# Reordering every engine's program in an 8-core gated cross-attention and two-expert block kernel

## The chip, the cores and the metric

The kernel runs on all 8 cores of one Trainium2 chip. Each core computes 256 of the 2048 tokens, and no core waits for another. The metric is the device time of the slowest core in microseconds (us): 85.6 us before the change, the median of 3 runs (85.51 to 85.64).

## The reference, cut to what matters

There are 32 sequences of 64 tokens, with 256 features of `x` and 128 features of a context `c`. Two layers follow each other. Layer 0 attends to the context within a sequence, gates the result and normalizes:

```
mem   = c @ W_mem.T
attn  = softmax(x @ mem.T / 16)
mc    = attn @ mem
gate  = sigmoid([x, mc] @ W_gate.T + b_gate)
x     = rmsnorm(x + gate * mc) * norm_w
```

Layer 1 has two experts, v and l. A mask picks one of them for each token:

```
h   = rms_norm(x) * ln_in
q, k, v = where(mask, h @ v_qkv, h @ l_qkv)          # 16 heads of 16
x  += where(mask, a @ v_dense, a @ l_dense)          # a = causal softmax attention with rotary positions
cq  = (rms_norm(x) * ln_cross) @ cq_w                # 16 heads of 8
ck, cv = split(c @ ckv_w)
x  += softmax_attention(cq, ck, cv) @ cdense_w
m   = rms_norm(x) * ln_mlp
x  += where(mask, mlp_v(m), mlp_l(m))                # silu(m @ gate) * (m @ up) @ down, 688 inner features
```

## The kernel before, in words

A core's 256 tokens are NT = 2 tiles of 128 tokens, so a tile holds two sequences. Nearly every step is a function of the tile `t`; the names below carry it as their first argument. All of PSUM is in use: each tile owns four banks, SC(t, 0), SC(t, 1), G(t) and H(t).

**Order.** There is no planner at run time. Each engine's program is one hand-written list of calls at the end of its block: SyncE's loads from L263, ScalarE's list from L475, VectorE's from L778, GpSimd's from L891, TensorE's from L1286. Every engine takes its list strictly in order, and each call waits on semaphores for its inputs. A call whose input is late therefore holds up all calls behind it on its engine.

**Weights.** Large weights are used as a high and a low float32r part, so a product of two split operands is three TensorE products. `chunks` (L179) lists 15 loads: 0 to 3 are the qkv weights, 4 the dense weights, 5 to 10 gate and up, 11 to 14 down. They go through `stage`, a ring of RING = 5 slots. `load_chunk(n)` (L257) waits for the low part of chunk n - 5 before it loads chunk n. `split_chunk` (ScalarE, L295) or `split_hi` (VectorE, L569) makes the high part, and `split_lo` (VectorE L574, GpSimd L844) the low part.

**Layer 0.** `q0_product` (TensorE) needs `xw`, the first load. ScalarE's `q0_out` copies it, `scores0` multiplies, VectorE's `softmax0_and_picks` (L602) and ScalarE's `exp0` make the probabilities, `probs0_t` turns them, `p0_t_out` copies them, `attend0` and `am_out(t)` give the attended context, `context_gate(t)` adds the context's part to the gate sums that `gate_x(t, k)` and `gate_bias(t)` opened in G(t), and ScalarE's `gate(t)` takes the tanh. VectorE's `fuse(t)` (L647) gives the fused tile, which `fused_t(t)` turns. `x_tok`, `wmt` and `ctx_tok` are transposes of inputs. `positions` (VectorE, L633) and `trig_product` prepare the rotary tables.

**Attention.** `split_ft(t)` on ScalarE and VectorE write the high and low part of the turned tile. `qkv_high`, `qkv_low` and `qkv_values` are the products, `rotary(t, part)` and `k_out(t)` run on VectorE, `keys_t` and `queries_t` on TensorE, `values_out(t)`, `fill_vblk(t)` (L409, four copies) and `q_out(t)` on ScalarE. `scores(t)`, `highest(t, k, c)` (the row maximum), `less_top` (its subtraction), `probs` (the exponential on ScalarE), `probs_t`, `probs_t_out`, `values` and `context` form a softmax attention; k is 0 for the causal and 1 for the cross attention, and c counts the two halves of a tile's heads. `dense(t)` and `add_dense(t)` close the attention; `cross_input_t`, `cross_q`, `cross_scores`, then `cross_context_t`, `cross_dense` and `add_cross` make the cross attention. The mean squares (`squares_*`, ScalarE) go to GpSimd's `root(n, t)` for the power of -1/2.

**Last stage.** `mi_high`, `mlp_input_t`, `mi_high_out` and `mi_low_out` prepare the last stage's input; `gate_up(t, j)`, `turn_h(t, j)` and `down(t)` are its products. `first_warm`, `warm_start`, `warm_gate`, `warm_probs` and `warm_norm` multiply zeros: they keep TensorE busy and compute nothing.

Of the kernel before, what the change touches and what calls it, by code (L numbers as in the profile page):

```python
# [49 lines left out]
def build_program(nc, a, out):  # L50
    with ExitStack() as ctx:
# [63 lines left out]
        b_row = sb("b_row", [1, D])  # L115
# [140 lines left out]
        def _(sp):  # L256
# [34 lines left out]
        def _(act):  # L291
# [207 lines left out]
            split_chunk(4)  # L499
            squares_g(1)  # L500
            trig_scale(0)
            residual(0)
            split_chunk(5)
            values_out(0)
            trig_scale(1)
            fill_vblk(0)
            q_out(0)
            split_chunk(6)
            split_chunk(8)
# [6 lines left out]
            probs_t_out(0, 0, 1)  # L516
            fill_vblk(1)
            probs(1, 0, 0)
            probs(1, 0, 1)
            ctx_t_out(0)  # L520
            ck_blocks()
            probs_t_out(1, 0, 0)
            split_chunk(10)
            probs_t_out(1, 0, 1)
            squares_x2(0)
            x2_t_out(0)
            split_chunk(9)
            cq_out(0)
            ctx_t_out(1)
            split_chunk(13)  # L530
            probs(0, 1, 0)
            probs(0, 1, 1)
            probs_t_out(0, 1, 0)
            x2_t_out(1)
            probs_t_out(0, 1, 1)
            cq_out(1)
            squares_x2(1)
            split_chunk(7)
            cctx_t_out(0)
            probs(1, 1, 0)  # L540
            probs(1, 1, 1)
            squares_x3(0)
            probs_t_out(1, 1, 0)
            probs_t_out(1, 1, 1)
            mi_high(0)
            split_chunk(14)
            mi_high_out(0)
            cctx_t_out(1)
            split_chunk(11)
            tanh_part(0, 0)  # L550
            squares_x3(1)
            mi_high(1)
            tanh_part(0, 1)
            split_h(0, 0)
            mi_high_out(1)
            tanh_part(0, 2)
            split_chunk(12)
            split_h(0, 1)
            tanh_part(1, 0)
            split_h(0, 2)  # L560
            tanh_part(1, 1)
# [6 lines left out]
        def _(dve):  # L568
# [211 lines left out]
            ones_in_blocks()  # L780
            positions()
# [11 lines left out]
            split_lo(3)  # L793
            split_ft(0)
# [3 lines left out]
            k_out(0)  # L798
            rotary(1, 1)
            rotary(1, 0)  # L800
            highest(0, 0, 0)
            highest(0, 0, 1)
            k_out(1)
# [3 lines left out]
            ctx_t_low(0)  # L807
            cv_blocks()
            add_dense(0)
            context(1, 0)  # L810
            ctx_t_low(1)
            highest(0, 1, 0)
            highest(0, 1, 1)
            add_dense(1)
            context(0, 1)
            highest(1, 1, 0)
            highest(1, 1, 1)
            add_cross(0)
            x3_weigh(0)
            mi_low(0)  # L820
            context(1, 1)
            mi_low_out(0)
            add_cross(1)
            x3_weigh(1)
            mlp(0, 0)
            mi_low(1)
            mi_low_out(1)
            mlp(0, 1)
            h_low(0, 0)
            mlp(0, 2)  # L830
            h_low(0, 1)
            h_low(0, 2)
            mlp(1, 0)
            mlp(1, 1)
            h_low(1, 0)
# [7 lines left out]
        def _(pool):  # L843
# [53 lines left out]
            root(0, 1)  # L897
            cross_q_weights()
            root_both(1)
            split_lo(5)  # L900
            split_lo(4)
            split_lo(6)
            split_lo(8)
            root(2, 0)
            split_lo(9)
            split_lo(10)
            split_lo(13)
            root(2, 1)
            split_lo(7)
            root(3, 0)  # L910
            split_lo(14)
            split_lo(11)
            root(3, 1)
            split_lo(12)

        @block.tensor
        def _(pe):
# [21 lines left out]
            def warm_start():  # L939
                idle_product(H(0))  # L940
# [348 lines left out]
            warm_start()  # L1289
            q0_product()  # L1290
            wmt()
            ctx_tok()
# [28 lines left out]
            qkv_high(1, 0)  # L1321
            qkv_high(0, 1)
# [5 lines left out]
            queries_t(0)  # L1328
            qkv_values(1)
            mask(0)  # L1330
# [18 lines left out]
            probs_t(1, 0, 1)  # L1349
            values(1, 0, 0)  # L1350
            cross_input_t(0)
            values(1, 0, 1)
            warm_probs(1, 0)
            cross_q(0)
            context_t(1)
            cross_scores(0)
            dense(1)
            less_top(0, 1, 0)
            less_top(0, 1, 1)
            probs_t(0, 1, 0)  # L1360
            cross_input_t(1)
            probs_t(0, 1, 1)
            values(0, 1, 0)
            cross_q(1)
            values(0, 1, 1)
            cross_scores(1)
            warm_probs(0, 1)
            cross_context_t(0)
            less_top(1, 1, 0)
            cross_dense(0)  # L1370
            less_top(1, 1, 1)
            probs_t(1, 1, 0)
            probs_t(1, 1, 1)
            warm_norm()
            values(1, 1, 0)
            values(1, 1, 1)
            mlp_input_t(0)
            warm_norm()
            warm_norm()
            cross_context_t(1)  # L1380
            gate_up(0, 0)
            cross_dense(1)
            gate_up(0, 1)
            turn_h(0, 0)
            mlp_input_t(1)
            gate_up(0, 2)
            turn_h(0, 1)
            gate_up(1, 0)
# [89 lines left out]
```

## Time and profile before

| | before |
|---|---|
| time, median of 3 runs | 85.6 us |
| time of the profiled execution | 85.7 us |
| span of its slowest core (core 1) | 83.9 us |
| spans of the eight cores | 82.7 (core 3) to 83.9 us |
| TensorE products, busy | 78.3 us, 93% of the span |
| VectorE / ScalarE / GpSimd busy | 43.1 / 47.4 / 31.0 us |
| loads and stores | 8.61 MB |

The profile shows one execution on its slowest core. The span runs from the first to the last instruction; 1.8 us of the profiled execution's time lie around it. Busy time of TensorE includes the products of zeros, and the ends of its instructions are modelled, so the distance between the starts of two rows says more of what a step costs than a row's own duration. In a row of the timeline, equal instructions that follow each other are merged; "x4" is their number, and a bracket at the end is idle time of the engine before it and what ended it. A float32 product is two instructions in the records.

### The profile page before, as it was taken

Reading aid. Unit: us, or ns where it says so; the run is one execution under the profiler, and the core shown is the slowest. Engines: PE = TensorE matmul, PEld = TensorE weight load, DVE = VectorE, ACT = ScalarE, POOL = GpSimd, SP = SyncE. Lnnn points to the kernel's source line nnn. Section 1 sums busy time; section 2 is a strip of 40 time slices with the busy share of each in tenths; the row PEclk is TensorE's granted clock in tenths of the full one; section 3 lists DMA queues with packets and bytes.
Section 4 is the critical chain, followed back from the end, with each engine's and each line's share of the span. In section 5 each row is a group of like instructions: output and inputs, shape, how many; then the busy total and the mean of one; then the engine's idle time right before and its main releaser. Section 6 shows DMA issues by size and latency. Waiting matters only on the chain.

```text
span 83.9 us, 1632 instructions; the slowest of 8 cores (82.7 to 83.9 us)
## 1 busy us (share of the span) xinstructions
PE 78.3 (93%) x618; PEld 62.9 (75%) x618; DVE 43.1 (51%) x117; ACT 47.4 (56%) x117; POOL 31.0 (37%) x33
## 2 busy tenths in 40 slices
PE   4999999999999999999979979999999999999960
PEld 4977766778979668887558757888898679866850
DVE  1102768799698836384581373806385135402520
ACT  6007846999887797899729779824526303201000
POOL 4600000056999993002894285666104700000000
PEclk9999999999999999999999999999999999999999
DMA  2898999596871392810040001600000000000101
GB/s 21 286 161 263 308 328 331 180 266 203 207 258 47 54 279 40 301 53 0 0 100 33 0 0 10 240 8 0 0 0 0 0 0 0 8 0 0 55 8 63
DMA packets 3321, 8.61 MB, mean 103 GB/s; under 512 B 369, under 2 KB 882, under 8 KB 3314
## 3 DMA queue, kind: packets, MB, share of 16 engines
q1 hardware_dynamic: 3314, 8.52, 34.8%
q8 instruction: 5, 0.08, 0.4%
q14 instruction: 2, 0.02, 0.1%
HBM read 8.25 MB, written 0.26 MB: 101 GB/s over the span
## 4 chain that ended last, share of the span: by engine, by line
PE 87%; DVE 4%; ACT 4%; issue 1%; DVEq 0%
PE ps L919 78%; PE ps L1155 4%; ACT sm L425 2%; DVE top L696 2%; PE ps L1250 1%; PE ps L1199 1%; PE ps L1181 1%; PE ps L1009 1%; DVE inv L704 1%; DVE ctx_n L708 1%; ACT sm L293 1%; DVE y L584 1%; ACT vblk L308 0%; ACT w_l L293 0%; DVE cctx_n L708 0%
## 5 line engine op out<-in xcount | busy, mean ns | idle before, releaser
L848 POOL TENSOR_TENSOR gu_lo<-stage,gu_hi 128x1024 fp32r<-128x1024 f32 (+1 forms) x6 | 12.8, 2143 | 0.8 <-ACT gu_hi L293 0.8
L852 POOL TENSOR_TENSOR rms<-mean_sq,minus_half 128x1 f32<-128x1 f32 x6 | 3.8, 639 | 20.2 <-ACT kblk L308 9.9
L848 POOL TENSOR_TENSOR down_lo<-stage,down_hi 128x512 fp32r<-128x512 f32 (+1 forms) x4 | 7.3, 1831 | 7.4 <-ACT down_hi L293 7.4
L919 PE MATMUL ps<-gu_hi,t_hi 128*128 128x512 f32 (+1 forms) x24 | 9.5, 396 | 0.0
L919 PE MATMUL ps<-gu_lo,t_hi 128*128 128x512 f32 (+1 forms) x24 | 8.9, 372 | 0.0
L919 PE MATMUL ps<-idle 128*128 128x256 f32 x31 | 7.4, 377 | 1.2 <-DVE idle L587 1.2
L468 ACT ACTIVATE h<-ps 128x256 f32<-128x256 f32 (+1 forms) x6 | 2.2, 362 | 9.5 <-PE ps L919 9.5
L919 PEld LDWEIGHTS ps<-idle 128*128 128x128 f32 x31 | 5.7, 256 | 2.1 <-DVE idle L587 1.2
L581 DVE TENSOR_TENSOR h_lo<-ps,h_hi 128x256 fp32r<-128x256 f32 x6 | 2.5, 422 | 6.7 <-ACT h_hi L293 6.7
L919 PE MATMUL ps<-gu_hi,t_lo 128*128 128x512 f32 (+1 forms) x24 | 6.0, 371 | 0.0
L919 PE MATMUL ps<-down_hi,h_hi 128*128 128x256 f32 (+3 forms) x18 | 6.0, 352 | 0.0
L696 DVE TENSOR_REDUCE top<-ps 128x8 fp32r<-128x512 f32 x8 | 5.1, 685 | 1.5 <-PE ps L919 1.5
L1155 PE MATMUL ps<-ident,sm 128*128 128x128 f32 x32 | 5.1, 281 | 0.8 <-ACT sm L425 0.6
L293 ACT ACTIVATE gu_hi<-stage 128x1024 fp32r<-128x1024 f32 (+1 forms) x6 | 5.8, 974 | 0.0
L919 PE MATMUL ps<-qkv_hi,t_hi 128*128 128x512 f32 (+1 forms) x16 | 5.6, 352 | 0.0
L919 PE MATMUL ps<-down_hi,h_lo 128*128 128x256 f32 (+3 forms) x18 | 5.5, 318 | 0.0
L919 PE MATMUL ps<-down_lo,h_hi 128*128 128x256 f32 (+3 forms) x18 | 5.4, 318 | 0.0
L919 PE MATMUL ps<-qkv_lo,t_hi 128*128 128x512 f32 (+1 forms) x16 | 5.4, 339 | 0.0
L919 PEld LDWEIGHTS ps<-gu_hi,t_hi 128*128 128x128 f32 x24 | 4.5, 188 | 0.9 <-issue 0.2
L293 ACT ACTIVATE sm<-ps 128x512 f32<-128x512 f32 x8 | 4.7, 601 | 0.8 <-PE ps L1155 0.6
L293 ACT ACTIVATE h_hi<-ps 128x256 fp32r<-128x256 f32 x6 | 2.3, 381 | 4.8 <-PE ps L919 4.7
L919 PEld LDWEIGHTS ps<-gu_lo,t_hi 128*128 128x128 f32 x24 | 4.5, 188 | 0.6
(180 smaller groups left out, 186.7 us busy)
## 6 DMA issues: line engine op xcount, KB each, us to landing
stage<-in_w_gu SPq DMA_DIRECT2D x4, 512.0 KB, 6.3
stage<-in_w_qkv SPq DMA_DIRECT2D x4, 384.0 KB, 8.1
stage<-in_w_down SPq DMA_DIRECT2D x2, 512.0 KB, 4.6
stage<-in_w_gu SPq DMA_DIRECT2D x2, 352.0 KB, 4.5
stage<-in_w_dense SPq DMA_DIRECT2D x1, 512.0 KB, 9.3
w_late<-in_w_late SPq DMA_DIRECT2D x1, 512.0 KB, 9.7
xw<-in_xw SPq DMA_DIRECT2D x1, 384.0 KB, 3.9
gxf<-in_gxf SPq DMA_DIRECT2D x1, 313.0 KB, 6.1
```

The lines of the kernel that those rows point to most:

```text
L293: return act.activation(out_, in_, ACT.Copy, scale=scale)
L425: act.activation(sm[:, t, c, :].rearrange("p (j n) -> p j n", j=2), half_banks(t, c), ACT.Exp, scale=float(HD) ** -0.5 if k == 0 else rms[ ...
L468: act.activation(h_part(t, j), ps[:, part_bank(t, j), 0:PARTS[j]], ACT.Tanh, scale=0.5).then_inc(th_r, 1)
L581: return dve.tensor_tensor(out_, full, f32(hi_part), ALU.subtract)
L584: return dve.scalar_tensor_tensor(out=out_, in0=in0, scalar=factor, in1=in1, op0=ALU.mult, op1=ALU.add)
L696: dve.tensor_reduce(top[:, t, c, :].rearrange("p (j g) -> p j g", j=2), half_banks(t, c).rearrange("p j (g s) -> p j g s", s=S), AX_X, ALU ...
L704: dve.reciprocal(inv[:, t, :, :], pv[:, :, 2 * width:block_]).then_inc(inv_r[k], 1)
L708: last = dve.tensor_tensor(to[:, :, e, :], pv[:, :, e * width:(e + 1) * width], inv[:, t, :, e:e + 1].to_broadcast([P, PAIRS, width]), ALU ...
L848: pool.tensor_tensor(lo, stage[0:rows, n % RING, 0:cols], f32(hi), ALU.subtract).then_inc(w_lo_r[n % RING], 1)
L852: pool.tensor_tensor(rms[:, n, t:t + 1], mean_sq[:, n, t:t + 1], minus_half[:, :], ALU.pow).then_inc(rms_r[n], 1)
L919: return pe.matmul(o, lhs, rhs, start=start, stop=stop, skip_group_check=True)
L1155: last = pe.transpose(ps[:, SC(t, c), i * P:(i + 1) * P], sm[:, t, c, i * P:(i + 1) * P], ident[:, :])
```

## The change

Only the order of calls is changed, in the lists of all five engines. No call is added or removed, and no instruction inside a call differs. The same idle products are there, some at other places. In short:

- SyncE: `w_gate_m` and `b_row` are loaded ahead of `gxf`; chunk 0 ahead of 1; chunks 5 and 7 ahead of 4 and of `w_late`, though 5 and 7 wait for a free slot; the late chunks in the order 6, 10, 8, 9, 14, 12, 13, 11.
- TensorE: transposes of `x` and `W_mem` ahead of `q0_product`; `scores0` and `gm_product` ahead of all `gate_x`; `trig_product` behind `context_gate`; `scores(1)` between the two `less_top` of tile 0, and the two tiles' steps interleaved from there; both `values(1, 0, c)` ahead of `dense(0)`; `cross_dense(1)` ahead of `gate_up(0, 0)`.
- ScalarE: `split_chunk(1)` and `split_chunk(2)` behind both `gate`; `fill_vblk(1)`, `q_out(1)` and `split_chunk(7)` ahead of `probs(0, 0, 0)`.
- VectorE: `positions` behind the softmax of layer 0; `split_lo(1)` behind `fuse(1)`, both `weigh` later; `ones_in_blocks` behind `k_out(0)`.
- GpSimd: low parts of the chunks in the order 5, 4, 7, 9, 10, 6, 8, 13, 14, 12, 11, with the roots placed between them.

The diff, cut to its core:

```diff
             sp.dma_start(c_t[:, :], a["c_t"]).then_inc(c_in, 16)
+            sp.dma_start(w_gate_m, a["w_gate_m"]).then_inc(gate_m_in, 16)
+            sp.dma_start(b_row[:, :], a["b_gate"]).then_inc(b_in, 16)
             sp.dma_start(gxf[:, :], a["gxf"]).then_inc(gxf_in, 16)
-            sp.dma_start(b_row[:, :], a["b_gate"]).then_inc(b_in, 16)
-            sp.dma_start(w_gate_m, a["w_gate_m"]).then_inc(gate_m_in, 16)
+            load_chunk(0)
             load_chunk(1)
-            load_chunk(0)
             load_chunk(2)
             load_chunk(3)
             sp.dma_start(norm0[:, :], a["norm0"]).then_inc(norm0_in, 16)
+            load_chunk(5)
             load_chunk(4)
+            load_chunk(7)
             sp.dma_start(w_late[:, :], a["w_late"]).then_inc(late_in, 16)
-            load_chunk(5)
             load_chunk(6)
+            load_chunk(10)
             load_chunk(8)
-            load_chunk(7)
             load_chunk(9)
-            load_chunk(10)
+            load_chunk(14)
+            load_chunk(12)
             load_chunk(13)
             load_chunk(11)
-            load_chunk(14)
-            load_chunk(12)
...
             act.preload_act_table(ACT.Exp)
+            wmt_out()
             q0_out()
-            wmt_out()
+            mask_tables()
             c_tok_out(0)
-            c_tok_out(1)
-            mask_tables()
             bias_high()
             exp0()
             gm_out()
+            c_tok_out(1)
             p0_t_out()
+            am_out(0)
+            am_out(1)
+            diagonals(0)
+            diagonals(1)
+            gate(0)
+            gate(1)
             split_chunk(1)
-            am_out(0)
-            diagonals(0)
-            trig_out()
-            am_out(1)
-            gate(0)
-            diagonals(1)
-            gate(1)
             split_chunk(2)
-            squares_f(0)
             split_ft(0)
             split_ft(1)
+            squares_f(0)
+            trig_out()
             squares_g(0)
             squares_f(1)
+            trig_scale(0)
+            squares_g(1)
+            values_out(0)
+            residual(0)
+            fill_vblk(0)
+            trig_scale(1)
+            split_chunk(5)
+            q_out(0)
             split_chunk(4)
...
             values_out(1)
+            fill_vblk(1)
             q_out(1)
+            split_chunk(7)
             probs(0, 0, 0)
             probs(0, 0, 1)
             probs_t_out(0, 0, 0)
+            probs(1, 0, 0)
+            probs_t_out(0, 0, 1)
+            probs(1, 0, 1)
+            probs_t_out(1, 0, 0)
             residual(1)
...
             softmax0_and_picks()
             bias_low()
+            positions()
             split_hi(0)
-            split_lo(1)
             split_lo(0)
             fuse(0)
             fuse(1)
+            split_lo(1)
+            split_hi(3)
             split_lo(2)
-            split_hi(3)
+            split_lo(3)
             weigh(0)
+            split_ft(0)
             weigh(1)
...
             warm_start()
             warm_start()
-            warm_start()
+            x_tok(0)
+            x_tok(1)
+            wmt()
             q0_product()
-            wmt()
-            ctx_tok()
             warm_start()
             warm_start()
             warm_start()
             warm_start()
+            warm_start()
+            ctx_tok()
+            scores0()
+            gm_product()
+            gate_x(0, 0)
+            gate_x(0, 1)
             gate_x(1, 0)
-            gate_x(0, 0)
-            scores0()
-            x_tok(0)
-            x_tok(1)
+            probs0_t()
             gate_x(1, 1)
-            gate_x(0, 1)
-            gm_product()
-            probs0_t()
-            gate_bias(0)
             attend0()
             gate_bias(1)
-            trig_product()
+            gate_bias(0)
             context_gate(0)
             context_gate(1)
-            warm_gate()
+            trig_product()
...
             scores(0)
+            keys_t(1)
+            queries_t(1)
             mask(1)
-            queries_t(1)
             less_top(0, 0, 0)
-            keys_t(1)
+            scores(1)
             less_top(0, 0, 1)
             probs_t(0, 0, 0)
-            scores(1)
+            less_top(1, 0, 0)
             probs_t(0, 0, 1)
+            less_top(1, 0, 1)
             values(0, 0, 0)
-            less_top(1, 0, 0)
+            probs_t(1, 0, 0)
             values(0, 0, 1)
-            less_top(1, 0, 1)
-            ctx_kv()
+            probs_t(1, 0, 1)
+            values(1, 0, 0)
             context_t(0)
-            probs_t(1, 0, 0)
+            values(1, 0, 1)
             dense(0)
```

## Rows read from the trace of the kernel before

**Rows 1.** The page's parts 1 and 4: engine or shares of the span.

```profile
PE 78.3 (93%) x618; PEld 62.9 (75%) x618; DVE 43.1 (51%) x117; ACT 47.4 (56%) x117; POOL 31.0 (37%) x33
PE 87%; DVE 4%; ACT 4%; issue 1%; DVEq 0%
```

**Rows 2.** The list of cores: span and mean granted clock of core 1.

```profile
core 1: 83.9 us, clock 1.000
```

**Rows 3.** Timeline of TensorE, start: start us, us, engine, line, operation, names, shapes.

```profile
4.66 2.07 PE L919 MATMUL ps<-xw 128*128 128x256 f32 x4
6.53 0.54 PE L995 MATMUL ps<-ident,xw 128*128 128x128 f32 x2
...
7.75 1.13 PE L919 MATMUL ps<-gxf,xw 128*128 128x256 f32 x4
8.81 0.45 PE L919 MATMUL ps<-c_t,q 128*64 128x64 f32 x8
...
12.22 0.67 PE L919 MATMUL ps<-p,c_tok 64*128 64x64 f32 x8
...
13.58 1.98 PE L919 MATMUL ps<-w_l,am 128*128 128x512 f32 x4
...
17.78 0.54 PE L919 MATMUL ps<-qkv_hi,t_hi 128*128 128x512 f32 x1
```

**Rows 4.** The same timeline of core 3: q0_product.

```profile
4.54 1.32 PE L919 MATMUL ps<-xw 128*128 128x256 f32 x4
```

**Rows 5.** Timeline of ScalarE, start.

```profile
7.39 1.12 ACT L293 ACTIVATE c_tok<-ps 64x128 f32<-64x128 f32 x4
8.54 0.31 ACT L293 ACTIVATE ident_r<-ident 128x128 fp32r<-128x128 f32 x1
...
9.96 0.31 ACT L328 ACTIVATE p<-p 128x128 f32<-128x128 f32 x1
...
14.74 0.38 ACT L376 ACTIVATE f<-ps 128x256 f32<-128x256 f32 x1 [0.69 <-PE ps L919]
```

**Rows 6.** Timeline of VectorE, around the fuse.

```profile
12.93 1.83 DVE L578 TENSOR_TENSOR qkv_lo<-stage,qkv_hi 128x768 fp32r<-128x768 f32 x2 [1.02 <-ACT qkv_hi L293]
15.16 0.42 DVE L651 SCALAR_TENSOR_TENSOR f<-f,ps 128x256 f32<-128x256 f32 x1 [0.40 <-ACT f L376]
```

**Rows 7.** Groups of ScalarE by shape: busy us, mean ns of one, idle before.

```profile
L293 ACT ACTIVATE gu_hi<-stage 128x1024 fp32r<-128x1024 f32 x4 | 4.1, 1050 | 0.0
...
L293 ACT ACTIVATE vblk<-v_tok 64x128 f32<-64x128 f32 x8 | 2.5, 307 | 0.1
```

**Rows 8.** Timeline of ScalarE, values_out(0) and the first exponentials.

```profile
23.28 0.47 ACT L293 ACTIVATE v_tok<-ps,rms 128x256 f32<-128x256 f32 x1 [0.61 <-PE ps L919]
...
29.40 1.20 ACT L425 ACTIVATE sm<-ps 128x512 f32<-128x512 f32 x2 [0.24 <-PE ps L919]
```

**Rows 9.** Timeline of TensorE, from the first attention to the last stage.

```profile
33.09 0.66 PE L919 MATMUL ps<-vblk,sm 128*64 128x34 f32 x16
...
35.83 0.47 PE L919 MATMUL ps<-dense_hi,ctx_hi 128*128 128x512 f32 x1
...
49.11 0.60 PE L919 MATMUL ps<-w_late,cctx_t 128*128 128x256 f32 x2
...
53.84 0.51 PE L919 MATMUL ps<-gu_hi,t_hi 128*128 128x512 f32 x1
...
56.76 0.59 PE L919 MATMUL ps<-w_late,cctx_t 128*128 128x256 f32 x2
```

**Rows 10.** The last piece of the chain that ended last.

```profile
81.27 0.48 DVE y L584
```

**Rows 11.** Timeline of GpSimd: the dense weights' low part.

```profile
25.11 2.39 POOL L848 TENSOR_TENSOR dense_lo<-stage,dense_hi 128x1024 fp32r<-128x1024 f32 x1
```

**Rows 12.** DMA issues: KB each, median us to landing.

```profile
stage<-in_w_gu SPq DMA_DIRECT2D x4, 512.0 KB, 6.3
...
stage<-in_w_gu SPq DMA_DIRECT2D x2, 352.0 KB, 4.5
```

More of the change, by code:

```diff
@@ L514, in _ @@
             probs_t_out(0, 0, 0)
+            probs(1, 0, 0)
+            probs_t_out(0, 0, 1)
+            probs(1, 0, 1)
+            probs_t_out(1, 0, 0)
             residual(1)
[L516 to L519, printed above, removed]
+            probs_t_out(1, 0, 1)
             ctx_t_out(0)
-            ck_blocks()
-            probs_t_out(1, 0, 0)
             split_chunk(10)
-            probs_t_out(1, 0, 1)
+            split_chunk(9)
+            split_chunk(6)
+            ctx_t_out(1)
             squares_x2(0)
             x2_t_out(0)
-            split_chunk(9)
+            ck_blocks()
             cq_out(0)
-            ctx_t_out(1)
-            split_chunk(13)
+            split_chunk(8)
+            squares_x2(1)
+            x2_t_out(1)
             probs(0, 1, 0)
+            cq_out(1)
             probs(0, 1, 1)
             probs_t_out(0, 1, 0)
-            x2_t_out(1)
             probs_t_out(0, 1, 1)
[L536 to L539, printed above, removed]
             probs(1, 1, 0)
             probs(1, 1, 1)
-            squares_x3(0)
+            cctx_t_out(0)
             probs_t_out(1, 1, 0)
             probs_t_out(1, 1, 1)
+            squares_x3(0)
             mi_high(0)
-            split_chunk(14)
+            cctx_t_out(1)
             mi_high_out(0)
-            cctx_t_out(1)
-            split_chunk(11)
-            tanh_part(0, 0)
             squares_x3(1)
             mi_high(1)
+            split_chunk(14)
+            mi_high_out(1)
+            split_chunk(13)
+            tanh_part(0, 0)
             tanh_part(0, 1)
+            split_chunk(12)
+            tanh_part(0, 2)
+            split_chunk(11)
+            tanh_part(1, 0)
             split_h(0, 0)
-            mi_high_out(1)
-            tanh_part(0, 2)
-            split_chunk(12)
+            tanh_part(1, 1)
             split_h(0, 1)
-            tanh_part(1, 0)
             split_h(0, 2)
-            tanh_part(1, 1)
             split_h(1, 0)
@@ L798, in _ @@
             k_out(0)
+            ones_in_blocks()
             rotary(1, 1)
@@ L801, in _ @@
             highest(0, 0, 0)
+            k_out(1)
             highest(0, 0, 1)
-            k_out(1)
             highest(1, 0, 0)
@@ L896, in _ @@
             root_both(0)
-            root(0, 1)
-            cross_q_weights()
             root_both(1)
             split_lo(5)
+            cross_q_weights()
+            root(0, 1)
             split_lo(4)
+            split_lo(7)
+            split_lo(9)
+            root(2, 0)
+            root(2, 1)
+            split_lo(10)
             split_lo(6)
+            root(3, 0)
             split_lo(8)
-            root(2, 0)
-            split_lo(9)
-            split_lo(10)
+            root(3, 1)
             split_lo(13)
-            root(2, 1)
-            split_lo(7)
-            root(3, 0)
             split_lo(14)
+            split_lo(12)
             split_lo(11)
-            root(3, 1)
-            split_lo(12)
         @block.tensor
@@ L1321, in _ @@
             qkv_high(1, 0)
+            warm_gate()
             qkv_high(0, 1)
@@ L1342, in _ @@
             values(0, 0, 1)
-            less_top(1, 0, 1)
-            ctx_kv()
+            probs_t(1, 0, 1)
+            values(1, 0, 0)
             context_t(0)
-            probs_t(1, 0, 0)
+            values(1, 0, 1)
             dense(0)
             warm_probs(1, 0)
-            probs_t(1, 0, 1)
-            values(1, 0, 0)
+            warm_probs(1, 0)
+            context_t(1)
+            ctx_kv()
             cross_input_t(0)
-            values(1, 0, 1)
-            warm_probs(1, 0)
+            dense(1)
@@ L1354, in _ @@
             cross_q(0)
-            context_t(1)
             cross_scores(0)
-            dense(1)
+            cross_input_t(1)
             less_top(0, 1, 0)
+            cross_q(1)
             less_top(0, 1, 1)
             probs_t(0, 1, 0)
-            cross_input_t(1)
+            cross_scores(1)
             probs_t(0, 1, 1)
             values(0, 1, 0)
-            cross_q(1)
+            less_top(1, 1, 0)
             values(0, 1, 1)
-            cross_scores(1)
-            warm_probs(0, 1)
+            less_top(1, 1, 1)
@@ L1368, in _ @@
+            warm_norm()
+            probs_t(1, 1, 0)
+            warm_norm()
             cross_context_t(0)
-            less_top(1, 1, 0)
+            probs_t(1, 1, 1)
             cross_dense(0)
[L1371 to L1374, printed above, removed]
             values(1, 1, 0)
             values(1, 1, 1)
+            warm_norm()
+            warm_probs(0, 1)
+            cross_context_t(1)
             mlp_input_t(0)
-            warm_norm()
@@ L1379, in _ @@
-            warm_norm()
-            cross_context_t(1)
+            cross_dense(1)
             gate_up(0, 0)
-            cross_dense(1)
+            mlp_input_t(1)
             gate_up(0, 1)
+            gate_up(0, 2)
+            gate_up(1, 0)
             turn_h(0, 0)
-            mlp_input_t(1)
-            gate_up(0, 2)
+            gate_up(1, 1)
             turn_h(0, 1)
-            gate_up(1, 0)
             turn_h(0, 2)
-            gate_up(1, 1)
             turn_h(1, 0)
             gate_up(1, 2)
+            down(0)
@@ L1393, in _ @@
             turn_h(1, 1)
-            down(0)
             turn_h(1, 2)
```

38 lines of the change are left out of this document (12 added, 26 removed).

## The prediction

> **What bounds the kernel now.** I read the page first, then the cores, then TensorE's timeline from end to end, and last the other engines' timelines wherever TensorE waited. The page: products fill 93% of the span and carry 87% of the chain that ended last [rows 1], so an order can only win where TensorE waits or multiplies zeros. The cores: their spans differ by up to 1.2 us, and all of it arises before `attend0`; from there on the eight timelines run in parallel. TensorE's timeline falls into three parts. Up to 17.78 us [rows 3] it follows the latency of layer 0's softmax. From there to 53.84 us [rows 9] two tiles' attentions alternate, with products of zeros and short waits between them. From 53.84 to the last step at 81.27 us [rows 9, 10] the last stage's products stand back to back, and no order shortens them.
>
> The sum is made against the profiled execution's 85.7 us (span 83.9, 1.8 around it), 0.1 above the median of the runs.
>
> **Front, up to the first qkv product.** Four transposes of `x` and two of `W_mem` now precede `q0_product`. The two at 6.53 take 0.54 us with the end of the last, some 0.2 apart [rows 3]; I count 0.22 for each: 1.3 us. The four q0 products lie 0.47 us apart where they are slow (4.66 to 6.53), and products of the same size 0.26 apart afterwards (7.75 to 8.81) [rows 3]. So q0 starts at 5.9 in place of 4.66; with TensorE speeding up near 6.5, as on this core now, it ends near 7.3, 0.5 later. `scores0` gives that back: it no longer stands behind two `gate_x` (1.06 us) that wait for `gxf`, only behind five products of zeros and two transposes, and starts near 8.0 in place of 8.81 [rows 3]. ScalarE limits next. After `q0_out` (7.65) come the mask tables and `bias_high` (1.42, from 8.54 to 9.96) and one half of the `c_tok` copies (0.57 of 1.12) [rows 5]: `exp0` at 9.65, 0.3 earlier. `positions`, about 1.2 us, leaves VectorE's way and now ends near 12.3, ahead of `split_hi(0)` and `split_lo(0)`, which end at 13.8; `fuse(0)` needs VectorE at 14.5, so both are hidden, and each 0.1 us beyond 0.7 would cost 0.1. Behind `exp0` TensorE no longer has `gm_product` in front of `probs0_t`, and ScalarE no `gm_out` in front of `p0_t_out`: `attend0` at 11.45 in place of 12.22. Then two bias pairs (0.86) and `attend0` (0.6) stand before `context_gate(0)`, in place of 1.36 from 12.22 to 13.58 [rows 3]: it starts at 12.9, 0.65 earlier. `gate(0)` goes from 14.74 [rows 5] to 14.1 and `fuse(0)` from 15.16 [rows 6] to 14.5. The two `split_lo` that took 1.83 us ahead of the fuse [rows 6] are now one ahead and one behind; the latter ends at 17.1, half a microsecond before the product that needs it. First qkv product: 17.2, against 17.78: **-0.6**.
>
> SyncE's queue: `gxf` moves behind 256 KB and lands about 0.9 us later, near 8.6; its first users now stand at 9.1 (VectorE) and 9.4 (TensorE). Chunk 5's wait for `split_lo(0)` (13.8) holds back chunk 4, and chunk 7's wait (18.4) holds back `w_late` and 6. All four land by 26 us and are used from 25 (chunk 5), 26 (4) and 28 us (`w_late`) on: nothing.
>
> **From 17.2 to the first exponential.** TensorE has work throughout; 12 high and low qkv products later, `scores(0)` ends at 27.6, 0.5 earlier than now. ScalarE does not follow. `values_out(0)` starts at 22.75 in place of 23.28 [rows 8]. From there to `probs(0, 0, 0)` stand two `values_out`, `residual(0)`, two `fill_vblk` (four copies of 307 ns each [rows 7]), `trig_scale(1)`, two `q_out` and three chunks (1050 ns each [rows 7], 0.96 from start to start): 7.35 us without a pause. That makes 30.1, against 29.40 [rows 8]: **0.7 later than now**. This is the change's main loss: `fill_vblk(1)` and chunk 7 come ahead of the exponential, where now the former follows it. `scores(1)` would wait for the same list (`q_out(1)`), to 29.1.
>
> **From there to dense(0).** With ScalarE rid of `fill_vblk(1)`, four exponentials and four copies follow each other in 5 us. `values(0, 0, 1)`, now at 33.09 [rows 9], starts at 33.4, and `dense(0)` at 36.0 against 35.83 [rows 9]: **+0.2**. But tile 1's `values`, which now follow `dense(0)`, are then done.
>
> **Cross attention.** `dense(1)` (1.5 us) moves into tile 0's wait for its residual and copy, `ctx_kv` too. Tile 0's first cross subtraction comes 0.15 earlier than now; `cross_scores(1)` and the other subtractions enter its waits, and `cross_dense(0)`, now at 49.11 [rows 9], comes at 49.05: **0**. Tile 1 is about 2 us ahead: its last probabilities are copied by 50.1.
>
> **To the last stage.** So `mlp_input_t(0)` is no longer behind `values(1, 1, c)`. Square, root and scaling take 50.15 to 51.8, the turned input is copied at 53.0, and `gate_up(0, 0)` starts at 53.05 against 53.84: **-0.8**. `cross_dense(1)`, which stands between two `gate_up` at 56.76 [rows 9] and takes about 0.4 with its switch, goes into a wait: **-0.4**. The low parts of 8, 13, 14, 12 and 11 follow GpSimd's `root(3, 0)`; chunk 8 is ready at 53.1 and needed at 57, chunk 11 at 65 and needed at 70: nothing. The five late reorderings of `turn_h`, `tanh_part` and `h_low` have their inputs at least 0.3 us ahead: nothing, with +0.3 as their bound.
>
> Sum: -0.8 - 0.4 = -1.2 us; 85.7 becomes 84.5, and on the median **84.4**. Switching TensorE between kinds of products costs 0.1 to 0.2 each, and I took the longer spacing of the rows; at the shorter one, ten switches in the middle part give another 0.7, which is the lower end, 83.6. Longer ones give 84.9.
>
> **Rivals.** *The clock comes late* (25%). The granted clock reads 1.000 [rows 2], yet q0's products stand at the spacing of the 1.2 GHz level, and later ones at that of 2.4 GHz [rows 3]; on core 3, whose span is the shortest, q0 took 1.32 us in place of 2.07 [rows 4]. So the start of the fast level differs by core, and before it every core had multiplied without a break. The change puts six transposes and a wait of 0.4 us there (one product of zeros fewer). If the transposes do not raise the clock, the slowest core stays slow over q0, five products of zeros and `scores0`: `exp0` at 10.75, TensorE's queue to `probs0_t` at 12.3, `attend0` at 12.95. That is 1.4 later than forecast: 85.8 us, between 85.1 and 86.4. It decides where the rise falls behind 8 us. The Trainium skill, TensorE: Matmul & The Clock Gate, section Part 4: PE-mode transpose, says that transposes do not count as TensorE being busy in the way products do; by that rule this rival holds. No row here shows it, since all transposes of this kernel follow products.
>
> *Chunk 9 is late* (10%, slower). It now waits for the low part of chunk 4, a 2.39 us step [rows 11] that ends at 32.1, and ScalarE takes its high part ahead of `ctx_t_out(1)`. At the 4.5 us of its like [rows 12] it lands at 36.6, when ScalarE reaches it. Each microsecond past 36.8 is a microsecond on both `ctx_t_out(1)` and `dense(1)`; at 6.3 us, what larger chunks take, the cost is 1.7: 86.1 us. Against it: it is alone on the queue then.
>
> *ScalarE takes it all* (8%): the delay of 0.7 at the first exponential stays to the end and meets the gain behind: 85.6 us.
>
> *The short spacing holds* (12%): 83.7 us.
>
> **How the numbers follow.** Forecast 45%, short spacing 12%, late clock 25%, chunk 9 10%, ScalarE 8%. About 0.2% can be told from no change. The late clock is faster in 10 of its 25 parts, the same in 4. Faster: 45 + 12 + 10 = 67%; same: 4 + 7 = 11%; slower: 22%. The range of 83.6 to 86.1 leaves out a few parts at either end; the forecast's own range is 83.9 to 84.9.
>
> **What the profile would show.** q0's products behind the transposes, `scores0` near 8.0, the first qkv product near 17.2; ScalarE without a pause from 22.75 to an exponential near 30.1; `dense(0)` near 36.0; `gate_up(0, 0)` near 53.05; nothing new behind it. q0's spacing shows the clock. A wait of ScalarE for a load near 36 would show chunk 9. The prediction is wrong if the exponential's delay is carried past `dense(0)`, or if `attend0` is not earlier on the slowest core.

## The result and the profile after

The changed kernel takes **89.0 us** (median of 5 runs, 88.5 to 89.1) against 85.6 beside it: ratio 1.036, 95% interval 1.033 to 1.040. The forecast was 84.4, and 89.0 lies outside its range of 83.6 to 86.1 as well. Here and below, ratios, intervals and counts of cores leave out executions in which a whole die ran slower, so a ratio can differ a little from the quotient of the two medians. The profiled execution took 88.8 us with a span of 87.0 (before: 85.7 and 83.9).

The page of after, its busy line and its chain by engine, which answer to [rows 1], and the row of granted clock in 40 slices:

```profile
PE 79.2 (91%) x618; PEld 64.0 (74%) x618; DVE 43.8 (50%) x117; ACT 48.2 (55%) x117; POOL 30.6 (35%) x33
PEclk9999999999999999999999999659999999999999
...
PE 76%; ACT 11%; DVE 6%; issue 3%; POOL 1%; DVEq 0%; ACTq 0%
```

The same 618 products now fill 91% of a longer span, and TensorE carries 76% of the chain in place of 87%. The clock row has a dent at slices 26 and 27, where the last stage begins. The cores of after, with their granted clock:

```profile
core 1: 86.9 us, clock 0.960
...
core 5: 84.7 us, clock 1.000
...
core 7: 87.0 us, clock 0.980
```

Seven cores lie at 0.960 to 0.980. Core 5 keeps the full clock and is 2.3 us shorter than the slowest, yet its 84.7 us are still more than the 83.9 of the slowest core before. So two things add up, and the clock is only one of them. The view of TensorE's waits on core 7 (us in total, times, longest) names the other:

```profile
PE ps L919 <- DVE mi_lo L746: 1.5, 1, 1.5
...
PE ps L919 <- ACT q_t L293: 0.6, 1, 0.6
```

`mi_lo` at L746 is VectorE's `mi_low`, the low part of the last stage's input. VectorE's timeline around it on core 7 of after, then the same step of before (core 1):

```profile
53.00 1.96 DVE L746 SCALAR_TENSOR_TENSOR mi_lo<-f,rms,mi_hi 128x256 fp32r<-128x256 f32 x1 [0.54 <-ACT mi_hi L293]
```

```profile
49.74 0.42 DVE L742 TENSOR_TENSOR res<-ps,res 128x256 f32<-128x256 f32 x1 [0.42 <-PE ps L919]
50.20 0.97 DVE L738 TENSOR_TENSOR f<-res,w_late 128x256 f32<-128x256 f32 x1
52.45 0.48 DVE L746 SCALAR_TENSOR_TENSOR mi_lo<-f,rms,mi_hi 128x256 fp32r<-128x256 f32 x1 [1.28 <-ACT mi_hi L293]
```

The same instruction on the same sizes takes 1.96 us in place of 0.48. GpSimd's timelines, first core 7 of after, then core 1 of before:

```profile
51.81 0.55 POOL L852 TENSOR_TENSOR rms<-mean_sq,minus_half 128x1 f32<-128x1 f32 x1 [3.68 <-ACT vblk L308]
52.33 2.35 POOL L848 TENSOR_TENSOR gu_lo<-stage,gu_hi 128x1024 fp32r<-128x1024 f32 x1
```

```profile
48.54 2.35 POOL L848 TENSOR_TENSOR gu_lo<-stage,gu_hi 128x1024 fp32r<-128x1024 f32 x1 [0.39 <-ACT gu_hi L293]
51.12 0.55 POOL L852 TENSOR_TENSOR rms<-mean_sq,minus_half 128x1 f32<-128x1 f32 x1 [0.23 <-ACT vblk L308]
```

In after, `split_lo(8)` stands right behind `root(3, 0)` and runs from 52.33 to 54.68, over the moment at which `mi_low(0)` is due. `mi_low(0)` ends at 54.96, 0.28 behind GpSimd's instruction. In before the low part of chunk 7 ended at 50.89, ahead of the root. And there the sign already stood, unread: `x3_weigh` at 50.20, VectorE's step at L738, took 0.97 us while that low part ran; in after, with GpSimd idle, it takes 0.43. Its neighbour at L742 ran beside the same low part and took 0.42: it reads one of its two inputs from PSUM (`ps`), while L738 and `mi_low` read both from SBUF. TensorE on core 7 of after:

```profile
53.02 0.50 PE L919 MATMUL ps<-diag,mi_hi 128*128 128x256 f32 x2 [0.17 <-ACT mi_hi L293]
55.02 0.70 PE L919 MATMUL ps<-diag,mi_lo 128*128 128x256 f32 x2 [1.49 <-DVE mi_lo L746]
...
56.79 0.63 PE L919 MATMUL ps<-gu_lo,t_hi 128*128 128x512 f32 x1
57.22 0.63 PE L919 MATMUL ps<-gu_hi,t_hi 128*128 128x512 f32 x1
...
58.77 0.39 PE L919 MATMUL ps<-gu_hi,t_hi 128*128 128x512 f32 x1
59.00 0.39 PE L919 MATMUL ps<-gu_lo,t_hi 128*128 128x512 f32 x1
```

The `gate_up` products stand 0.43 us apart behind the wait and 0.23 apart from 58.77 on. The windows of TensorE on core 7 (length, busy, products, granted clock, DMA share, GB/s) show the level:

```profile
52.00:54.00 2.00, 1.03 (x5) 1.00 0.00 0
54.00:56.00 2.00, 0.98 (x4) 0.79 0.21 20
56.00:58.00 2.00, 2.00 (x6) 0.50 0.94 307
58.00:60.00 2.00, 2.00 (x9) 0.86 0.18 66
```

0.50 is the 1.2 GHz level. It follows three waits of TensorE, of 0.32, 0.17 and 1.49 us, between 52.2 and 55.0.

**The bill, by stages.** The starts of four marks on the slowest core of each profile (before core 1, after core 7; the other two kernels come below and are read on their slowest core at full clock), and the distances between them:

| us | before | after | e1 (core 1) | e11 (core 5) |
|---|---|---|---|---|
| first qkv product | 17.78 | 17.56 | 17.41 | 17.58 |
| from there to `dense(0)` | 18.05 | 19.28 | 19.24 | 18.95 |
| `dense(0)` to `gate_up(0, 0)` | 18.01 | 19.17 | 17.37 | 17.41 |
| `gate_up(0, 0)` to the last step | 27.43 | 28.20 | 27.01 | 27.00 |
| last step | 81.27 | 84.21 | 81.03 | 80.94 |

Core 5 of after, at full clock, has `dense(0)` at 36.23, `gate_up(0, 0)` at 54.98 and the last step at 82.06: 18.75 and 27.08. It waited for `mi_low` for as long as the others (1.48 us). So of core 7's 2.94 us, 1.4 are the wait (18.75 against e1's 17.37) and 1.5 the lower clock (0.4 ahead of `gate_up(0, 0)`, 1.1 behind it). All the rest of the change comes to zero: -0.2 at the front, +1.2 up to `dense(0)`, -0.65 behind it, -0.35 in the last stage.

### The profile page after: what moved, and what is told of

Same layout as the page of the kernel before. It is cut to its first block, busy times and chain, and to the rows that moved or that the text cites. A ratio compares the mean times of both kernels' runs of the same rounds, so it can differ in the third digit from the quotient of the medians.

```text
span 87.0 us, 1632 instructions; the slowest of 8 cores (84.7 to 87.0 us)
## 1 busy us (share of the span) xinstructions
PE 79.2 (91%) x618; PEld 64.0 (74%) x618; DVE 43.8 (50%) x117; ACT 48.2 (55%) x117; POOL 30.6 (35%) x33
## 4 chain that ended last, share of the span: by engine, by line
PE 76%; ACT 11%; DVE 6%; issue 3%; POOL 1%; DVEq 0%; ACTq 0%
PE ps L919 66%; PE ps L1155 5%; ACT vblk L293 3%; DVE mi_lo L746 2%; ACT ckblk L293 2%; PE ps L1250 2%; DVE res L584 1%; ACT dense_hi L293 1%; ACT v_tok L293 1%; PE ps L1009 1%; ACT q_t L293 1%; DVE top L696 1%; ACT sm L425 1%; POOL rms L852 1%; ACT vblk L308 1%
## 5 line engine op out<-in xcount | busy, mean ns | idle before, releaser
L919 PE MATMUL ps<-gu_hi,t_hi 128*128 128x512 f32 (+1 forms) x24 | 10.1, 422 | 0.0
L919 PE MATMUL ps<-gu_lo,t_hi 128*128 128x512 f32 (+1 forms) x24 | 9.4, 392 | 0.0
L919 PEld LDWEIGHTS ps<-gu_hi,t_hi 128*128 128x128 f32 x24 | 5.0, 208 | 0.8
L919 PEld LDWEIGHTS ps<-gu_hi,t_lo 128*128 128x128 f32 x24 | 4.4, 189 | 0.7
```

The costliest lines, as they stand in the source:

```text
L919: return pe.matmul(o, lhs, rhs, start=start, stop=stop, skip_group_check=True)
```

## The experiments

**e1_lo8_early.** The low part of chunk 8 ahead of the root, nothing else.

```diff
             split_lo(6)
+            split_lo(8)
             root(3, 0)
-            split_lo(8)
             root(3, 1)
```

> The changed kernel with one step moved: GpSimd takes the low part of chunk 8 ahead of root(3, 0) instead of right behind it. Theory (the low part, 2.35 us on GpSimd, holds up VectorE's mi_lo(0), TensorE stands idle for 1.5 us and its clock falls): mi_lo(0) takes 0.48 us in place of 1.96, the granted clock is 1.00 on all cores, the time falls by 1.5 us for the wait and 2.0 for the clock, to 85.3 to 85.7 us. Rival A (the clock falls for another reason, such as the many short waits and transposes of the new interleaving): mi_lo(0) is short, but the granted clock is still 0.96 to 0.98 and the time 87.2 to 87.6 us. Rival B (the loss lies ahead, in ScalarE's list before the first exponential): 88 us or more.

Measured: 85.96 us, ratio 1.004 (1.001 to 1.007). Core 1 of this kernel, VectorE:

```profile
52.81 0.48 DVE L746 SCALAR_TENSOR_TENSOR mi_lo<-f,rms,mi_hi 128x256 fp32r<-128x256 f32 x1 [0.53 <-ACT mi_hi L293]
```

Moving one call takes back 3.1 of the 3.4 us. `mi_low` is at 0.48 again, on all eight cores. The time is 0.3 us above the range that the theory gave, and one core of the profiled execution still has a clock of 0.976; e8_warm_gaps below takes that up. The forecast's gain of 1.2 us doesn't appear.

**e2_before_lo7_late.** The converse, on the kernel before.

```diff
-            split_lo(7)
             root(3, 0)
+            split_lo(7)
             split_lo(14)
```

> The kernel before with one step moved: GpSimd takes the low part of chunk 7 (2.35 us) behind root(3, 0) instead of ahead of it, so that it runs when VectorE's mi_lo(0) is due. Theory: mi_lo(0) takes 1.5 us or more in place of 0.48, TensorE waits for it for about 1.3 us, the clock falls on most cores, and the time rises from 85.6 to 88 to 89 us. Rival A (the clock falls for another reason): the time rises by the wait alone, to 86.6 to 87.0 us, with the granted clock at 1.00. Rival B: the time stays at 85.6 us.

Measured: 88.24 us, ratio 1.030 (1.026 to 1.035). VectorE and then GpSimd on core 1 of this kernel, which kept the full clock:

```profile
49.91 0.43 DVE L738 TENSOR_TENSOR f<-res,w_late 128x256 f32<-128x256 f32 x1
52.16 1.83 DVE L746 SCALAR_TENSOR_TENSOR mi_lo<-f,rms,mi_hi 128x256 fp32r<-128x256 f32 x1 [1.82 <-ACT mi_hi L293]
```

```profile
51.35 2.36 POOL L848 TENSOR_TENSOR gu_lo<-stage,gu_hi 128x1024 fp32r<-128x1024 f32 x1
```

The one move makes the kernel before nearly as slow as the whole change does (2.6 of the 3.4 us), with both effects: `mi_low` at 1.83 and six cores at 0.976 to 0.980. TensorE's wait for it is 1.18 us here. `x3_weigh` falls from 0.97 to 0.43 at the same time, as the low part left it.

**e5_dose_704.** A shorter instruction in the same place: `split_lo(8)` ahead, and `split_lo(10)`, of 704 columns in place of 1024, behind `root(3, 0)`.

> The changed kernel with the low part behind root(3, 0) exchanged for a shorter one: chunk 8 (128x1024, 2.35 us) goes ahead of it, chunk 10 (128x704, 1.65 us) stands behind it. Theory (VectorE waits until GpSimd's instruction ends, whatever its length): mi_lo(0) ends 0.7 us sooner, after 1.25 us in place of 1.96. The clock falls on fewer or as many cores, so the time is 0.7 to 1.5 us under the changed kernel's 89.0: 87.3 to 88.3 us. Rival (both engines share the memory at a lower rate, so a shorter step on GpSimd changes VectorE's little): mi_lo(0) still takes 1.7 us or more and the time stays above 88.5 us.

Measured: 88.00 us, ratio 1.027 (1.024 to 1.031). Core 7, VectorE and then GpSimd:

```profile
52.15 1.29 DVE L746 SCALAR_TENSOR_TENSOR mi_lo<-f,rms,mi_hi 128x256 fp32r<-128x256 f32 x1 [0.53 <-ACT mi_hi L293]
```

```profile
51.49 1.68 POOL L848 TENSOR_TENSOR gu_lo<-stage,gu_hi 128x704 fp32r<-128x704 f32 x1
```

`mi_low` ends 0.27 behind GpSimd's end (53.44 against 53.17), as it did in after. GpSimd's instruction is 0.67 shorter, `mi_low` too, as the theory had it. TensorE's wait is 0.82 us, and six cores still have a clock of 0.961 to 0.980.

**e4_memset_there.** e1 with two stores of zeros by GpSimd (`h_hi`, `h_lo`, 1.38 us each) behind `root(3, 0)`. `h` is written anew later.

> As e1_lo8_early (low part of chunk 8 ahead of root(3, 0)), with two fills of 128x1536 each, together about 2.8 us, on GpSimd right behind root(3, 0), where the low part stood. They write tiles that are written again before they are read. They keep GpSimd as busy in SBUF as the low part did, but read nothing from it. Theory, with the sharper form that only GpSimd's reads stand in the way of VectorE's second SBUF input: mi_lo(0) takes 0.48 us and the time is that of e1_lo8_early, 85.3 to 85.7 us. Rival C (any SBUF work of GpSimd stops VectorE): mi_lo(0) takes 1.2 us or more, and the time is 86.5 us or more.

Measured: 86.40 us, ratio 1.007 (1.003 to 1.010). Core 7, GpSimd and then VectorE:

```profile
52.10 1.38 POOL L910 MEMSET h_hi<- 128x1536 f32 x1
53.41 1.38 POOL L911 MEMSET h_lo<- 128x1536 f32 x1
```

```profile
52.79 0.49 DVE L746 SCALAR_TENSOR_TENSOR mi_lo<-f,rms,mi_hi 128x256 fp32r<-128x256 f32 x1 [0.53 <-ACT mi_hi L293]
```

GpSimd is busy over the whole of `mi_low`, and it takes 0.49, and 0.48 or 0.49 on the other cores. So a busy GpSimd is not enough. The low parts read SBUF and the stores only write it; they also differ in operation, which no run separates. The Trainium skill, SBUF — State Buffer, section Who interferes with whom, says that a VectorE instruction with two inputs in SBUF contends with a GpSimd instruction that reads SBUF, and not with one that only writes it. The same page, section SBUF: two separate sides, adds that whichever of the two starts first has the shared ports for its whole instruction. `mi_low` reads `f` and `mi_hi`, both in SBUF. The traces agree: 1.96 beside the low part against 0.48 without it, 0.49 beside the stores, 0.42 for the step at L742 with one input in SBUF, and ends that follow GpSimd's by 0.27 to 0.28.

The time is not what the theory said: 86.40 is above its 85.3 to 85.7 and close to rival C's 86.5. The clock accounts for it. In seven of the nine executions compared one to three cores have 0.974 to 0.980; the other two took 85.56 and 85.69. Why it falls more often here than in e1 is not shown.

**e3_warm_in_wait.** The change with 12 products of zeros between the two halves of `mlp_input_t(0)`, in the wait.

```diff
                 last.then_inc(mit_hi_mm, 1)
+                if t == 0:
+                    keep_warm(12, SC(0, 0))
                 pe.wait_ge(mi_lo_r, t + 1)
```

> The changed kernel with 12 more products of zeros on TensorE between the high and the low part of mlp_input_t(0), which is where it waits for mi_lo(0). The wait stays. Theory: mi_lo(0) still takes 1.96 us, but TensorE is idle for only 0.2 us, its granted clock stays at 1.00 on all cores, and the time falls by the clock's share alone, to 86.7 to 87.2 us. Rival A (the clock falls for another reason): it still falls, and the time stays at 88.5 to 89.1 us.

Measured: 87.42 us, ratio 1.017 (1.012 to 1.023). The core with the lowest clock, and core 5's products:

```profile
core 6: 84.2 us, clock 0.995
```

```profile
53.63 1.59 PE L919 MATMUL ps<-idle 128*128 128x256 f32 x12
55.32 0.51 PE L919 MATMUL ps<-diag,mi_lo 128*128 128x256 f32 x2
```

Every core has 0.995 or more (0.994 at least in the other executions), while `mi_low` still takes 2.00 us. 1.6 us come back: that was the clock's share. The time is 0.2 above the theory's range. Of the 1.5 left over e1 the trace gives 1.4 to the wait: `dense(0)` to `gate_up(0, 0)` takes 18.79 on core 5, against 17.37 in e1.

**e8_warm_gaps.** In e1 the clock still fell on one to three cores in six of ten executions. In the profiled one it fell on core 7, behind waits of 0.32 and 0.17 us among short products:

```profile
51.46 0.33 PE L1211 MATMUL ps<-ident,cctx_n 128*128 128x128 f32 x1 [0.32 <-DVE cctx_n L708]
51.97 0.50 PE L919 MATMUL ps<-diag,mi_hi 128*128 128x256 f32 x2 [0.17 <-ACT mi_hi L293]
...
53.92 0.63 PE L919 MATMUL ps<-gu_lo,t_hi 128*128 128x512 f32 x1
54.35 0.63 PE L919 MATMUL ps<-gu_hi,t_hi 128*128 128x512 f32 x1
```

So e1 with five products of zeros more (`warm_norm`), three ahead of `cross_context_t(1)` and two behind it.

> e1_lo8_early with five more products of zeros in TensorE's last short waits ahead of the last stage: three ahead of cross_context_t(1), two behind it. Theory (what e1_lo8_early still loses is the clock, which falls on some core in most executions while TensorE waits three times there): the granted clock stays at 1.00 on all cores, and the time is that of e1_lo8_early's undisturbed executions, 85.6 to 85.8 us, 0.2 to 0.4 under its median. Rival (the clock falls for what stands ahead of these waits): no change, 85.9 to 86.1 us; or the products lie in the way: above 86.1.

Measured: 85.59 us, ratio 0.999 (0.997 to 1.001), with clocks of 0.994 and more in the profiled execution: 0.4 us under e1, about what the fallen cores had cost it, and as the theory had it. It is no faster than before.

**e7_front_alone.** The kernel before with the change's order up to the first qkv product on all engines. One product of zeros also moves in between the qkv products, as in the change.

> The kernel before with the front of the changed one alone: its order up to the first qkv products on TensorE, up to both split_ft on ScalarE and VectorE, and the first loads up to norm0. Everything behind is the kernel before. Theory: first qkv product near 17.4 us on the slowest core, against 17.78, and as TensorE is filled behind it, the time falls by 0.3 us, to 85.2 to 85.5 us. Rival (the gain ends in ScalarE's and VectorE's lists before the first exponential): 85.6 us. Rival (the clock rises later with transposes ahead of q0): above 85.9 us, with q0's products at the slow spacing on more cores.

Measured: 85.77 us, ratio 0.999 (0.997 to 1.002). TensorE on core 7, the slowest:

```profile
4.77 1.11 PE L1009 MATMUL ps<-ident,xw 128*128 128x128 f32 x4 [0.25 <-DMA xw<-in_xw]
5.68 0.64 PE L995 MATMUL ps<-ident,xw 128*128 128x128 f32 x2
6.11 1.49 PE L919 MATMUL ps<-xw 128*128 128x256 f32 x4
...
17.63 0.53 PE L919 MATMUL ps<-qkv_hi,t_hi 128*128 128x512 f32 x1
```

Six transposes, 0.22 us each, stand between the landing of `xw` and q0 on this core, and its q0 products still begin at the slow spacing. On core 1 `xw` lands 0.1 later, but q0 takes 1.03 us and the first qkv product starts at 17.11. On the eight cores the first qkv product starts at 16.50 to 17.63 here and at 16.56 to 17.78 in before. The mean comes forward by 0.4 us (16.83 against 17.21), the slowest core by 0.15, and the slowest core is the metric. The forecast here, 85.2 to 85.5, missed in a second way too: TensorE is not filled behind the front as before. From the first qkv product to `dense(0)` every core takes 18.27 to 18.34 us, against 18.00 to 18.06, so 0.3 of the gain is lost there. One product of zeros more (0.12) is part of it; the rest is not explained.

**e6_act_list.** e1 with ScalarE's list relieved ahead of the first exponential.

```diff
             values_out(1)
-            fill_vblk(1)
             q_out(1)
-            split_chunk(7)
             probs(0, 0, 0)
...
             probs_t_out(0, 0, 1)
+            fill_vblk(1)
             probs(1, 0, 1)
             probs_t_out(1, 0, 0)
+            split_chunk(7)
             residual(1)
```

> e1_lo8_early with ScalarE's list also changed: fill_vblk(1) behind probs_t_out(0, 0, 1) and split_chunk(7) behind probs_t_out(1, 0, 0), no longer ahead of probs(0, 0, 0). If ScalarE's list sets the start of the first exponential, as the prediction said, that moves from about 30.7 to 29.2 us, and the time falls below that of e1_lo8_early by 0.3 to 0.8 us, to 85.2 to 85.6 us. Rival (the interleaved order of TensorE bounds the stretch anyway, or the moved steps now hold up tile 1 by as much): the exponential moves, but the time stays within 0.2 us of e1_lo8_early, 85.8 to 86.1 us.

Measured: 88.23 us, ratio 1.029 (1.025 to 1.033), 2.3 us above e1. TensorE on core 7:

```profile
34.85 0.66 PE L1155 MATMUL ps<-ident,sm 128*128 128x128 f32 x4 [0.57 <-ACT sm L425]
...
37.30 0.66 PE L919 MATMUL ps<-vblk,sm 128*64 128x34 f32 x16 [0.84 <-ACT sm L293]
...
38.38 0.63 PE L919 MATMUL ps<-dense_lo,ctx_hi 128*128 128x512 f32 x1
38.81 0.63 PE L919 MATMUL ps<-dense_hi,ctx_hi 128*128 128x512 f32 x1
```

The moved calls now stand in front of `probs(1, 0, 1)` and `probs_t_out(1, 0, 1)`. TensorE waits 0.57 and 0.84 us for them, and the clock falls once more: the `dense(0)` products stand 0.43 apart. The first exponential comes 11.72 us behind the first qkv product, against 13.2 in e1, and `dense(0)` 20.34 in place of 19.24. So the theory, that the exponential's start decides, fails, and the time lies outside the rival's range as well.

**e9_list_mended, e10_list_half, e11_list_mended2.** All on e8. The order of e11:

```diff
             q_out(0)
-            split_chunk(4)
             values_out(1)
-            fill_vblk(1)
+            split_chunk(4)
             q_out(1)
-            split_chunk(7)
+            fill_vblk(1)
             probs(0, 0, 0)
...
             probs_t_out(1, 0, 0)
-            residual(1)
+            split_chunk(7)
             probs_t_out(1, 0, 1)
             ctx_t_out(0)
+            residual(1)
```

e9 has `residual(1)` ahead of `split_chunk(7)` there, e10 leaves `split_chunk(7)` ahead of `probs(0, 0, 0)`.

> The kernel e8_warm_gaps with ScalarE's list mended: values_out(1) ahead of split_chunk(4), q_out(1) ahead of fill_vblk(1), split_chunk(7) behind residual(1). Against the kernel with only split_lo(8) early, where from the first qkv product to dense(0) pass 19.26 us and TensorE waits 0.6 us at 29.7 for q_out(1). Theory A (that wait is all that the list costs, because TensorE runs without a pause from there to dense(0)): no wait at scores(1), the first exponential 1.0 to 1.5 us earlier, first qkv product to dense(0) 18.65 us, each later stage 0.6 earlier, so about 0.6 us under e8_warm_gaps: 85.0 us. Theory B (ScalarE is the bound up to dense(0), whatever the order of its list): the same work takes the same time, dense(0) stays at 19.2 behind the first qkv product and the time at 85.6. Theory C (the zero products of e8 cover the last waits only; a new wait of TensorE before dense(0) lowers its clock, as in e6_act_list): 87 to 88 us with granted clocks of 0.98.

> The same, but split_chunk(7) stays ahead of probs(0, 0, 0), as in the change. If the place of q_out(1) behind fill_vblk(1) alone costs the time: 85.0 us, like e9. If the exponential then comes late and takes the wait's place (q_out(1) ends near 28.7 on a core whose first qkv product is at 17.4, then 1.27 us of fill_vblk(1) and 1.0 of chunk 7, so the exponential at 31.0 instead of 30.6): TensorE waits 0.6 to 1 us at probs_t(0, 0, 0), and the time is 85.6 to 86.0 us, with the clock falling where the wait is long.

> e9_list_mended with residual(1) behind ctx_t_out(0), so that split_chunk(7) no longer stands half a microsecond late in front of probs_t_out(1, 0, 1). In e9_list_mended dense(0) came 19.35 us behind the first qkv product on core 7: TensorE had reached context_t(0) 0.47 earlier than with the list of the change, and then waited 0.52 us for probs_t_out(1, 0, 1) at 36.14. Theory A (the wait for q_out(1) was the price of the list, and it can be bought back where ScalarE's pauses hold chunk 7): copy done 0.45 earlier, dense(0) at 18.9 behind the first qkv product, all behind it 0.4 earlier, 85.3 us, ratio 0.995. Theory B (ScalarE is full up to dense(1), so that any order of this list only moves the wait): dense(0) is earlier, but ctx_t_out(1), behind residual(1) and three high parts, makes dense(1) wait 0.3 to 0.5 us, and the time stays at 85.7 us.

Measured: e9 85.74 (ratio 1.000, 0.998 to 1.003), e10 85.92 (1.003, 1.000 to 1.005), e11 **85.34** (0.995, 0.993 to 0.997). The waits in TensorE's timelines ahead of `dense(0)`, of e9 on core 7, of e10 on core 5 and of e11 on core 5:

```profile
36.14 0.66 PE L919 MATMUL ps<-vblk,sm 128*64 128x34 f32 x16 [0.52 <-ACT sm L293]
```

```profile
31.45 0.66 PE L1155 MATMUL ps<-ident,sm 128*128 128x128 f32 x4 [0.82 <-ACT sm L425]
```

```profile
29.43 0.47 PE L919 MATMUL ps<-causal_r,ident_r 128*128 128x256 f32 x2 [0.20 <-DVE kblk L691]
...
35.94 0.66 PE L919 MATMUL ps<-vblk,sm 128*64 128x34 f32 x16
36.53 0.51 PE L919 MATMUL ps<-dense_hi,ctx_hi 128*128 128x512 f32 x1
```

In e9 `split_chunk(7)` came half a microsecond late behind `residual(1)`, and the wait moved to `probs_t_out(1, 0, 1)`. In e10 the late exponential took the wait's place. e11 leaves only the 0.20, and 0.3 of the 0.6 us that the wait for `q_out(1)` cost comes back. It is the one version that is faster than the kernel before, by about 0.3 us. e11 came out as its theory A said. e9 missed the 85.0 of its theory A, and its time is near that of B. e10 came out as its second case, except that the clock did not fall behind the wait of 0.82 us.

## Why the prediction was wrong

**The step that failed:** "The low parts of 8, 13, 14, 12 and 11 follow GpSimd's `root(3, 0)`; chunk 8 is ready at 53.1 and needed at 57 [...]: nothing." I costed the move by when its result is needed, and never by what runs beside it. The low part is ready in time (54.7). But it holds up VectorE's `mi_low(0)` by 1.5 us, and that stands on the path. e1 and e2 show the cause from both sides, e5 that its size follows GpSimd's instruction, and e4 that a store there does not do it; e3 splits the bill into about 1.5 for the wait and 1.6 for the clock that falls behind it. No rival named it. I looked for a late clock at the front, where TensorE is busy, and not at the one place where the change could make it idle.

**The gain of 1.2 us was mis-sized too**, to zero (e1, e8). The front was to give 0.6 and gave 0.2: `fuse(0)` starts at 14.60, near the 14.5 forecast, but `fused_t` stands behind `trig_product` and five products of zeros in TensorE's queue, which I left out (VectorE has the first fused tile at 15.47, and `fused_t` starts at 15.96; in before 16.03 and 16.11):

```profile
14.93 0.41 PE L919 MATMUL ps<-gxf,onehot 64*128 64x32 f32 x2
15.26 0.86 PE L919 MATMUL ps<-idle 128*128 128x256 f32 x5
15.96 1.89 PE L919 MATMUL ps<-diag,f 128*128 128x256 f32 x8
```

These are TensorE's rows on core 7 of after. ScalarE's list ran without a pause, as forecast, but 0.3 us longer (7.35 us from `values_out(0)` on, measured 7.64, from 23.14 to 30.78). `scores(1)` waits 0.6 us for `q_out(1)`, which the forecast named ("to 29.1") and gave no price. `dense(0)` came at 36.84 in place of 36.0, 0.36 of it from the front and most of the rest from the longer list. Behind `dense(0)` I forecast 17.05 us to `gate_up(0, 0)` and e1 takes 17.37. Only the -0.4 for `cross_dense(1)` out of the last stage stands (27.43 to 27.01). The prediction named "the exponential's delay is carried past `dense(0)`" as what would sink it. `dense(0)` is indeed 1.2 us later behind the first qkv product (19.28 against 18.05), and without the wait for `mi_low` the time is that of before, as in the rival with a chance of 8%. But the exponential's start is not what carries it: in e6 the exponential is as early as in before, and `dense(0)` later still. e11 wins 0.3 of the 1.2 back; how the rest divides between ScalarE's list and TensorE's interleaved order is not shown.

**The late clock** (25%) fell. With six transposes ahead of it, q0 still speeds up: on core 7 of after the four products from 5.60 and the next group at 6.95 lie 0.34 apart on average, between 0.47 and 0.26 of [rows 3], and on four of the eight cores q0 takes 1.03 us in all (in before 1.13 at least). The rule of the Trainium skill cited for it (TensorE: Matmul & The Clock Gate, section Part 4: PE-mode transpose) would have had the transposes delay the rise; no core here shows that. **Chunk 9** (10%) fell as well: ScalarE takes three chunks from 36.59 on with no wait for a load.

## What to carry to other kernels

A move on GpSimd is costed twice: by when its result is needed, and by which two-input VectorE instructions on SBUF operands it will run over. One of these on the critical path costs nearly what is left of GpSimd's instruction (1.48 us of 1.68 left in after, 0.81 of 1.02 in e5). Where the same instruction has two durations in the trace of before (`x3_weigh` at 0.97 and 0.43), that is the warning, at no cost. And where TensorE is kept busy with products of zeros, a new wait can be paid twice, as idle time and as a lower clock behind it; zeros in that wait buy the second part back, not the first. Its length alone does not tell: in before every core waits 0.55 us near 44, in e10 0.82 us near 31, and no clock of these kernels reads less than 0.994 in the executions compared, while it fell on six of eight cores of e5 behind 0.82 us that follow waits of 0.32 and 0.17.

## What the runs showed that was not expected

A wait of TensorE of 1.5 us is followed by the 1.2 GHz level on seven of eight cores in the profile and on five to seven in the other executions, at a price of 1.6 us (e3 against after); the windows of core 7 above add up to 3.4 us at 0.50. In e1 the same fall came on one to three cores in six of ten executions, in the profiled one behind no longer waits than 0.32 and 0.17 us between short products, and five small products of zeros there stopped it: no core of e8 to e11 has less than 0.994 in the executions compared. Why one core falls and its neighbour, with the same instructions, does not (core 5 of after) stays open.
